# Fast-weight recurrence: state accumulated in PSUM, with errors scaled and the state copied out on ScalarE

### Which function is being tuned?

```python
xn = layernorm(x)                                   # x: (8, 1024, 256)
v = xn @ Wkv[d:].T + bkv[d:]
def step(W, inp):                                   # 1024 steps, W: (256, 256)
    xt, vt = inp
    y = xt @ W.T
    err = y - vt
    gW = 2.0 / (b * d) * (err.T @ xt)
    return W - eta * gW, y
_, s = scan(step, W0, (xn, v))
# top-6 router over 16 experts, weights renormalized to gate
g = silu(sum_e (xn @ expert_w[e]) * gate[:, e])
out = x + s * g
```

### What was edited?

The state is kept as a running sum in a PSUM bank of its own. One matmul with the identity puts the first state there; each chunk's gradient matmuls then accumulate into it. For that ScalarE writes the errors a second time, scaled by the negative step (`error_scaled`), which feeds `gradient`; the unscaled copy is still made, later, for the output. `update` becomes a copy from PSUM on ScalarE, behind the expert copy, and leaves VectorE. The bank is the one the eighth products had; these now share the Gram bank, so `gram` waits for the fourth factor of an earlier chunk and `product8` for the masked Gram matrix. On TensorE `product12` goes ahead of `gradient` and `fourths` ahead of `gram`; on VectorE `fourth_factor` moves from the start of the next iteration to where `update` mostly was; on ScalarE `normalize` goes first in the iteration.

```diff
-        eighth_bank = pb("eighth_bank", [P, 512])
+        state_bank = pb("state_bank", [P, 512])
...
+        eighth_ps, prod12_ps = gram_bank[0:FULL_M, P:P + 64], gram_bank[0:FULL_M, P + 32:P + 64]
+        prod8_ps = gram_bank[0:64, P:P + 64]
...
-        grad_ps = chain_bank[:, 2 * P:2 * P + HALVES * COLS]
+        state_ps = state_bank[:, 0:HALVES * COLS]
...
+            def error_scaled(j):
+                act.wait_ge(err_done, j + 1)
+                if j == 0:
+                    act.wait_ge(masks_scaled, 1)
+                nc.scalar.activation(err_scaled[:, j % 2, :], err_ps, ACT.Copy, scale=neg_g[:]).then_inc(step_ready, 1)
+
+            def update(j):
+                act.wait_ge(grad_done, j + 1)
+                act.wait_ge(state_ready, j + 1)
+                nc.scalar.activation(state, state_ps.rearrange("p (h c) -> p h c", h=HALVES),
+                                     ACT.Copy).then_inc(state_ready, 1)
...
             for k in range(1, LAST_ITER):
+                if chunk(k + NORM):
+                    normalize(k + NORM)
                 if chunk(k + TURN):
                     turned_out(k + TURN)
                 if chunk(k + PROD4):
                     product4_out(k + PROD4)
-                if chunk(k):
-                    error_out(k)
+                error_scaled(k)
                 if chunk(k + SQUARE):
                     squares_out(k + SQUARE)
-                if chunk(k + NORM):
-                    normalize(k + NORM)
+                eighths_out(k + PROD4)
                 if chunk(k + SQUARE):
                     turned_squares_out(k + SQUARE)
-                if chunk(k + PROD4):
-                    eighths_out(k + PROD4)
+                error_out(k)
                 for g in group_after(k, MARKED):
                     exponent(g)
                 for j in experts_at(k):
                     experts_out(j)
+                update(k)
...
-            def update(j):
-                dve.wait_ge(grad_done, j + 1)
-                dve.wait_ge(state_ready, j + 1)
-                nc.vector.scalar_tensor_tensor(out=state, in0=grad_ps.rearrange("p (h c) -> p h c", h=HALVES),
-                                               scalar=neg_g[:], in1=state, op0=ALU.mult,
-                                               op1=ALU.add).then_inc(state_ready, 1)
...
                 if chunk(k - 1 + SQUARE):
                     second_factor(k - 1 + SQUARE)
-                if chunk(k - 1 + PROD4):
-                    fourth_factor(k - 1 + PROD4)
                 residual(k)
...
-                if not routed:
-                    update(k)
+                fourth_factor(k + PROD4)
...
-                if routed:
-                    update(k)
...
             def gram(j):
...
+                if j >= 2:
+                    pe.wait_ge(s0_ready, j - 1)
...
             def product8(j):
...
-                if j >= 1:
-                    pe.wait_ge(s0_ready, j)
+                pe.wait_ge(m1_ready, min(j + 2, CHUNKS))
...
             def gradient(j):
-                pe.wait_ge(err_ready, j + 1)
+                pe.wait_ge(step_ready, j + 1)
                 for h in range(HALVES):
-                    last = nc.tensor.matmul(grad_ps[:, h * COLS:(h + 1) * COLS],
-                                            xs[:, j % X_RING, h * P:(h + 1) * P], err[:, j, :], start=True, stop=True)
+                    last = nc.tensor.matmul(state_ps[:, h * COLS:(h + 1) * COLS],
+                                            xs[:, j % X_RING, h * P:(h + 1) * P], err_scaled[:, j % 2, :],
+                                            start=False, stop=True, skip_group_check=True)
...
+            def begin_state():
+
+                pe.wait_ge(state_ready, 1)
+                nc.tensor.matmul(state_ps.rearrange("p (h c) -> p h c", h=HALVES), ident[:], state, start=True,
+                                 stop=False, skip_group_check=True)
...
                 experts(k - 1, 5)
+                product12(k + PROD4)
                 gradient(k)
+                if chunk(k + SQUARE):
+                    fourths(k + SQUARE)
                 if chunk(k + GRAM):
                     gram(k + GRAM)
-                if chunk(k + SQUARE):
-                    fourths(k + SQUARE)
-                product12(k + PROD4)
```

More of the change, by code:

```diff
@@ L133, in program @@
         err = sb("err", [P, CHUNKS, COLS])
+        err_scaled = sb("err_scaled", [P, 2, COLS])
         top = sb("top", [P, CHUNKS, 8])
@@ L177, in program @@
         p4s_ps, prod4_ps = factor_bank[:, 0:p4s_w], factor_bank[:, p4s_w:p4s_w + 96]
-        eighth_ps, prod12_ps = eighth_bank[0:FULL_M, 0:64], eighth_bank[0:FULL_M, 32:64]
-        prod8_ps = eighth_bank[0:64, 0:64]
+        eighth_ps, prod12_ps = gram_bank[0:FULL_M, P:P + 64], gram_bank[0:FULL_M, P + 32:P + 64]
+        prod8_ps = gram_bank[0:64, P:P + 64]
         mem_ps, err_ps = chain_bank[:, 0:COLS + VR], chain_bank[:, P:P + COLS]
-        grad_ps = chain_bank[:, 2 * P:2 * P + HALVES * COLS]
+        state_ps = state_bank[:, 0:HALVES * COLS]
         norm_ps = e_bank[E_BANKS - 1][:, 0, 0:EXPERTS]
@@ L239, in program @@
         err_ready = sem("err_ready")
+        step_ready = sem("step_ready")
         grad_done = sem("grad_done")
@@ L602, in _ @@
             product4_out(1)
+            error_scaled(0)
             error_out(0)
             eighths_out(1)
+            update(0)
             turned_out(3)
@@ L785, in fourth_factor @@
                 dve.wait_ge(prod12_done, j + 1)
+                dve.wait_ge(s4_ready, j + 1)
                 r = j % S_RING
@@ L958, in _ @@
             third_factor(1)
+            masked_gram(2)
             statistics(8)
-            masked_gram(2)
             top_logits(0)
@@ L965, in _ @@
                 mean_and_variance(j)
-            update(0)
+            fourth_factor(1)
             for j in range(12, 14):
@@ L1031, in _ @@
             both_sums(G60)
-            fourth_factor(CHUNKS - 1)
             denominator(G60)
@@ L1162, in errors @@
                 pe.wait_ge(resid_ready, j + 1)
+                if j >= 1:
+                    pe.wait_ge(err_ready, j)
                 nc.tensor.matmul(err_ps, s0[:, j % S_RING, :], resid[:, j, :], start=True,
@@ L1213, in _ @@
             product4(1)
-            keep_warm(1)
+            begin_state()
             errors(0)
+            gram(2)
             product8(1)
-            gram(2)
             gradient(0)
+            product12(1)
             transposes(3)
-            product12(1)
             squares(2)
             turned_squares(2)
+            fourths(2)
             gram(3)
-            fourths(2)
             transposes(4)
```

### What did one profiled run look like?

How to read it: one execution, slowest core, us unless ns; L and a number is a source line. 1 busy time by engine, 2 the same in 40 slices (tenths; PEclk the granted TensorE clock), 3 DMA queues, 4 the chain that set the end, 5 groups by cost and what they waited for, 6 DMA issues and landing times. The chain is left out here.

```text
span 311.4 us, 8704 instructions; the slowest of 8 cores (305.8 to 311.4 us)
## 1 busy us (share of the span) xinstructions
PE 287.9 (92%) x2416; PEld 246.9 (79%) x2416; DVE 264.3 (85%) x1194; ACT 182.8 (59%) x682; POOL 174.4 (56%) x400
## 2 busy tenths in 40 slices
PE   7569999999999999999999999999999999999940
PEld 6558888888888888888888888888888878788720
DVE  1796466888989989998989899898989898999996
ACT  1425566666666676666666665766666666664420
POOL 3135252475538565665558554765468774665483
PEclk9785799999999999999999999999999999999995
DMA  4799500000000000000000000000000000000000
GB/s 113 231 301 325 193 3 1 2 3 0 12 0 12 3 1 11 2 11 0 12 3 9 3 8 3 3 8 2 12 2 8 3 12 0 13 4 7 5 4 17
DMA packets 4654, 10.61 MB, mean 34 GB/s; under 512 B 1664, under 2 KB 3328, under 8 KB 3712
## 3 DMA queue, kind: packets, MB, share of 16 engines
q1 hardware_dynamic: 4176, 9.44, 9.8%
q10 hardware_dynamic: 432, 0.63, 0.7%
HBM read 9.02 MB, written 1.05 MB: 32 GB/s over the span
## 5 line engine op out<-in xcount | busy, mean ns | idle before, releaser
L401 POOL TENSOR_TENSOR pair<-prod 128x256 f32<-128x256 f32 x62 | 46.7, 754 | 27.1 <-DVE prod L810 27.1
L379 POOL TENSOR_SCALAR_AFFINE_SELECT s<-m 128x128 f32<-128x128 f32 x64 | 21.8, 340 | 67.7 <-DVE m L765 67.7
L371 POOL TENSOR_TENSOR xt_lo<-xt,xt_hi 128x256 f16<-128x256 f32 x64 | 43.4, 678 | 19.2 <-ACT xt L535 19.2
L534 ACT ACTIVATE xt_hi<-t_bank 128x256 f16<-128x256 f32 x64 | 24.6, 384 | 48.4 <-PE t_bank L1079 48.4
L1185 PE MATMUL e_bank<-w_hi,xt_hi 128*128 128x512 f16 x128 | 49.1, 383 | 0.0
L1185 PE MATMUL e_bank<-w_lo,xt_hi 128*128 128x512 f16 x128 | 48.9, 382 | 0.0
L1185 PE MATMUL e_bank<-w_hi,xt_lo 128*128 128x512 f16 x128 | 45.2, 381 | 0.0
L1156 PE MATMUL chain_bank<-state_vr,xt 128*128 128x80 f32 x256 | 42.9, 291 | 1.3 <-DVE state_vr L799 0.9
L810 DVE TENSOR_TENSOR prod<-z_raw,gate 128x512 f32<-128x512 f32 x62 | 41.8, 677 | 0.1
L1169 PEld LDWEIGHTS chain_bank<-err,xs 128*128 128x128 f32 x252 | 38.5, 193 | 1.8
L519 ACT ACTIVATE xs<-x_all,shift,root 128x256 f32<-128x256 f32 x64 | 37.7, 591 | 0.8 <-DVE shift L695 0.8
(11 more groups left out here) (115 smaller groups left out, 825.1 us busy)
## 6 DMA issues: line engine op xcount, KB each, us to landing
x_all<-x_rows SPq DMA_DIRECT2D x7, 1024.0 KB, 17.4
x_all<-x_rows SPq DMA_DIRECT2D x1, 768.0 KB, 6.1
out_rows<-z_sum SPq DMA_DIRECT2D x12, 64.0 KB, 1.6
w_raw<-experts ACTq DMA_DIRECT2D x1, 512.0 KB, 7.2
x_all<-x_rows SPq DMA_DIRECT2D x1, 256.0 KB, 5.9
out_rows<-z_sum SPq DMA_DIRECT2D x8, 32.0 KB, 1.5
state_raw<-state_t ACTq DMA_DIRECT2D x1, 80.0 KB, 6.4
bias_eta<-bias ACTq DMA_DIRECT2D x1, 24.5 KB, 5.8
```

Of the source, the lines that this page charges most:

```text
L371: nc.gpsimd.tensor_tensor(xt_lo[:, r].rearrange("p h t -> p (h t)"), xt[:, r].rearrange("p h t -> p (h t)"), xt_hi[:, r].rearrange("p h t ...
L401: nc.gpsimd.tensor_tensor(pair[:, j % 3].rearrange("p e c -> p (e c)"), prod[:, j % 3, 0:half].rearrange("p e c -> p (e c)"), prod[:, j % ...
```

### How fast was the old version?

| | |
|---|---|
| Time, median of 3 runs | 312.0 us (311.85 to 313.31) |
| Profiled execution, its own time | 313.19 us |
| Span of its slowest core | 311.4 us |
| TensorE matmul busy | 287.9 us (92%) |
| VectorE busy | 264.3 us (85%) |
| ScalarE busy | 182.8 us (59%) |
| GpSimd busy | 174.4 us (56%) |

### What happened to the run time?

The edit cost 0.88% of the run time.

The changed kernel takes 315.4 us (median of 4 runs, 315.08 to 315.57) against 312.4 us for the kernel before on the same chip: a ratio of 1.0088, with a 95% interval from 1.0048 to 1.0127. The forecast was 306.5 us. The profiled execution took 315.08 us; its slowest core spans 313.1 us.

The account below looks back on a forecast made before the run. TensorE was taken to bound the loop, with its wait for VectorE's second factor as what could be won. Sum: 312.0 - 6.5 (VectorE relief) + 1 (ScalarE) = 306.5 us, range 302.5 to 312.5.

Parts of the forecast that it names:

- took an iteration's time on TensorE as given: TensorE bounds the loop; an iteration without routing work has almost no gap, two state readouts starting 4.02 us apart.
- The matmul count hardly changes: On TensorE: the wait for VectorE's second factor, 12.6 us over the middle, not the matmul count, is what can be won.
- asked only what it does to the second factor behind it: On VectorE the fourth factor (205 ns) moves into the previous iteration, so the second factor gains less than the whole update.
- The shorter end and start nothing certain: Outside the twelve groups of four (5 us) and eight pairs at the end (perhaps 1.5 us), no certain gain.
- The relief of VectorE: VectorE loses the state update, 282 ns 63 times; 0.42 us won per four iterations, 6.5 us in the sum.
- 1 us for ScalarE: Charge for ScalarE's scaled error copy and state copy, about 0.2 us each; some readouts late by up to 0.2 us.
- the wait that the prediction named: On TensorE, the next chunk's late first multiplication waits for VectorE's second factor: 0.62 us once, 12.6 us over the middle.
- The feared late state copy: Strongest counter-case: ScalarE's state copy, behind the expert copy, delays every readout 0.2 us; 62 make 12 us, kernel 318 us.

### Why was the prediction wrong?

The kernel was forecast at 306.5 us, faster by 5.5 than 312.0, and measured at 315.4 us, slower by 3.0 than 312.4. The step that failed is the one that took an iteration's time on TensorE as given and added no term for the new waits and the start.

**The main cause.** The move of the state brought in three costs, 8.2 us in all, against a relief of 5.4 us: a slower order of the matmuls on TensorE, a new wait of the Gram matrix for VectorE, and a slower start. With these undone, the start not fully, and the state still accumulated in PSUM and copied by ScalarE, the kernel took 307.3 us (0.9826 of the kernel before). The largest part, about 6.3 us (0.0202 of 312), comes from two choices made together: the eighth products were put in the Gram matrix's bank, and the order on TensorE was changed with it. With them in another bank the kernel took 312.2 us, and with the Gram matrix back ahead of the fourths as well 308.7 us. The rest is the start. By the intervals each of these differences is uncertain by 1 to 2 us, but the traces agree: the way from readout 6 to 48 (a readout is a chunk's first multiplication with the state) shrinks from 179.0 to 175.9 and to 172.7 us. The sharing makes the Gram matrix wait for the fourth factor of an earlier chunk, which in turn waits for the last eighth product, so that product has to go ahead of the Gram matrix; the fourths were put between the two as well. The shared bank with the Gram matrix ahead of the fourths was not tried, so it is not shown that the bank forced this order.

**"The matmul count hardly changes": the count is right, the conclusion failed.** The forecast took 4.02 us for a quiet iteration, one without waits, as given, because no matmul was added. The order of the same matmuls alone, put into the kernel before, made the quiet iteration 4.11 us and the kernel 317.4 us instead of 312.0. The single matmuls of a quiet iteration show where. Before, the gradient stood right behind a 512-column expert matmul; its second matmul came 28 ns after its first, and from its start to the Gram matrix it took 0.36 us:

```profile
145.21 0.53 PE L1169 MATMUL chain_bank<-err,xs 128*128 128x32 f32 x4
...
145.57 0.22 PE L1100 MATMUL gram_bank<-xt_hi 128*128 128x128 f16 x1
```

Behind the last eighth product its four matmuls (fp32, 128 weight columns, only 32 moving columns) all start 112 ns apart, and from its start to the fourths it is 0.45 us. Of the 0.08 us by which the iteration is longer the gradient makes 86 ns; the fourths behind it take 27 ns more and the readout, now behind the Gram matrix, 27 ns less. The Trainium skill, "TensorE: Matmul & The Clock Gate", section "LDWEIGHTS (loading the stationary operand)", gives a load by its columns divided by 1.2 in ns; an estimate from it is 107 ns for 128 columns and 60 for 72. The matmuls' steps in the trace are 112 and 61 ns, which agrees; the rows of the loads themselves last 193 and 146 ns and overlap one another. The Trainium skill, "TensorE: Matmul & The Clock Gate", section "Weight-path perf modes — Fast Weight Load (FWL) and DoubleRow", says that the fast load needs 128 weights and a type other than FP32. The fp16 Gram matmuls here, with 128 weight columns, step by 56 ns, which agrees.

**The new waits were not counted.** The change says that the Gram matrix waits for the fourth factor. The prediction moved that factor on VectorE and asked only what it does to the second factor behind it. The fourth factor comes late in the choosing iterations and, more, in every eighth iteration, in which VectorE prepares the normalization of the next eight chunks: TensorE waited 9.7 us for it between 60 and 290 us. Moving the eighth products to another bank took the wait away and won 2.7 us; over the groups of four (60 to 228 us), 3.7 us of 6.6 came back as a wait for the second factor, since VectorE was late in those iterations anyway.

**"The shorter end and start nothing certain": the start cost 2 us.** Putting normalization first on ScalarE made it wait 1.86 us for GpSimd in iteration 3, which lasts 5.35 us instead of 4.03. The reordered first chunks leave gaps of 0.35 to 0.61 us between TensorE's matmuls while its granted clock is at half, and the way from readout 0 to 2 went from 11.9 to 14.3 us in the mean of the cores. With that one normalization put back and dummy matmuls in the gaps, the kernel took 313.0 us. The normalization made about 1.0 us of it (iteration 3 took 4.36 us). The dummies' part is the granted clock: with them four of eight cores held it full from readout 0 to 2 and took 11.7 us there, while three that spent 6.8 us of it at half took 13.3 to 14.0 us, no better than the 13.6 to 13.7 us of the changed kernel's three cores with the same 6.8 us. What decides which core keeps its clock stays open.

**What was right.** The relief of VectorE was counted as 6.5 us, less 1 us for ScalarE; with the three costs out it measured 5.4 us net. That the sums agree is partly luck. Between readouts 6 and 48 that kernel is 5.7 us shorter than the kernel before. Counted by how much later each of TensorE's matmuls starts behind the one ahead than in a quiet iteration (means over the cores), the wait that the prediction named, ahead of the first multiplication of factors, shrank from 5.2 to 3.1 us only. Another 2.6 us disappeared ahead of the multiplication that gives the errors, which needs VectorE's residual and fourth factor, and 1.6 us ahead of the readout, which needed VectorE's state; the prediction named neither. The longer quiet iteration took 0.7 us back. The feared late state copy, which would have held up every readout by 0.2 us and made the time 318 us, did not come: it starts behind the expert copy, and between 60 and 290 us the profile of the changed kernel lists no wait of the readout for it, though ScalarE is busy 209.3 us instead of 182.8.

**What the accumulation cost.** Accumulation itself cost TensorE nothing that shows: a quiet iteration takes 4.04 us with it and 4.03 us before. Whether the state could share a bank was not tried. The Trainium skill, "PSUM — Partial Sum Buffer", section "The four PSUM rules", says that the first matmul of a group clears the written-marks of its whole bank, over each quarter of 32 partitions that it writes. No run here shows it.

### What carries over to other kernels?

On an engine that is full, a new order of the same instructions is a change of its own: price it by the steps between neighbours. Here narrow fp32 matmuls stepped by 112 ns for 128 weight columns, about the pace of a weight load, and one behind a 512-column matmul had its successor after 28 ns. When a buffer takes a place in another's bank, write down each wait that this adds and which engine is late at that moment; here, in the groups of four (60 to 228 us), 6.5 us of waits disappeared ahead of one matmul (8.6 to 2.1 us), and 6.6 us came up ahead of another. Look at the first iterations separately: an instruction moved to the head of an in-order queue holds up all behind it for what would have been ready later, here 1.86 us on ScalarE.

### What was not expected of the hardware?

The matmuls' pace depends on what stands ahead of them: with the eighth products in another bank and the Gram matrix ahead of the fourths the gradient still steps by 112 ns, yet the quiet iteration is 4.04 us again instead of 4.11, because the fourths' first step falls from 166 to 138 ns and the readout's from 125 to 85. In these kernels no price per matmul held, only the sum over an order. And a wait does not vanish with its cause: of the 6.6 us that the shared bank cost TensorE in the groups of four, 3.7 us reappeared at the next instruction that needs VectorE.
